# Output biases of a mixture-of-experts kernel: from gate-weighted products in the shared stage to three-row products in the routed units

**Profiler page.** How to read it: one execution, slowest core, us unless ns; L and a number is a source line. 1 busy time by engine, 2 the same in 40 slices (tenths; PEclk the granted TensorE clock), 3 DMA queues, 4 the chain that set the end, 5 groups by cost and what they waited for, 6 DMA issues and landing times.

```text
span 653.0 us, 13545 instructions
## 1 busy us (share of the span) xinstructions
PE 492.1 (75%) x3817; PEld 354.5 (54%) x3817; DVE 525.5 (80%) x1220; ACT 445.8 (68%) x842; POOL 371.3 (57%) x382
## 2 busy tenths in 40 slices
PE   1788407874786999999587878756868999999770
PEld 1333107871433468988475666643433489999560
DVE  4788798886886758999687888874886679999992
ACT  2499997875543668989567588736543589999650
POOL 6000073336877777777577222157767737777773
PEclk9999857896888999999899999976887999999996
DMA  8810000004232544555731222102325235456953
GB/s 280 226 24 2 1 0 1 0 3 149 72 107 90 122 104 88 96 105 106 175 82 55 76 83 80 33 30 74 111 74 126 78 66 101 100 105 133 230 131 136
DMA packets 111962, 59.69 MB, mean 91 GB/s; under 512 B 76538, under 2 KB 101076, under 8 KB 111892
## 3 DMA queue, kind: packets, MB, share of 16 engines
q1 hardware_dynamic: 102804, 40.07, 26.0%
q0 software_dynamic: 9088, 18.76, 9.9%
HBM read 16.27 MB, written 23.90 MB: 62 GB/s over the span
## 4 chain that ended last, share of the span: by engine, by line
PE 29%; issue 22%; DVE 22%; POOL 11%; ACT 9%; DMA 4%; SPq 2%; ACTq 0%; DVEq 0%; POOLq 0%
POOL expert_results L822 6%; PE PC L1413 4%; PE PC L1363 2%; DVE big L2083 2%; PE PC L1364 2%; PE PC L1365 2%; DVE side L2097 2%; PE PA L1200 2%; DMA side<-expert_results 2%; PE PA L1283 2%; POOL routed_rows L772 1%; PE PC L1415 1%; PE PA L1285 1%; PE PA L1284 1%; PE PA L1395 1%
## 5 line engine op out<-in xcount | busy, mean ns | idle before, releaser
L822 POOL DMA_INDIRECT expert_results<-side,DG x156 | 164.3, 1053 | 65.0 <-issue 47.5
L772 POOL DMA_INDIRECT routed_rows<-big,SLQ x128 | 142.8, 1115 | 56.4 <-issue 44.2
L1413 PE MATMUL PC<-W,big 128*128 x624 | 117.6, 275 | 23.6 <-DVE side L2097 23.5
L1103 ACT ACTIVATE SC<-PA,B1T,scl 128x256 f32<-128x256 f32 x208 | 101.1, 582 | 16.0 <-PE PA L1397 10.9
L2086 DVE SCALAR_TENSOR_TENSOR big<-SC,scl,big 128x1024 f16<-128x1024 f32 x78 | 100.2, 1284 | 2.8
L1415 PE MATMUL PC<-W,big 128*128 x468 | 86.7, 220 | 0.0
L1413 PEld LDWEIGHTS PC<-W,big 128*128 128x128 f16 x624 | 58.0, 98 | 35.6 <-issue 29.3
L2083 DVE TENSOR_SCALAR big<-SC,scl 128x1024 f16<-128x1024 f32 x78 | 67.3, 863 | 6.0 <-ACT SC L1103 6.0
L704 POOL TENSOR_TENSOR RS<-VA,halfneg 128x4 f32<-128x4 f32 x24 | 27.3, 1138 | 64.2 <-DVE VA L1678 64.1
L1113 ACT ACTIVATE big<-PC,DG 128x128 f32<-128x128 f32 x156 | 50.6, 392 | 18.1 <-PE PC L1413 13.9
L1103 ACT ACTIVATE SC<-PB,B1T,scl 128x256 f32<-128x256 f32 x104 | 51.0, 597 | 11.4 <-DVE big L2086 9.5
(11 more groups left out here) (287 smaller groups left out, 1200.6 us busy)
## 6 DMA issues: line engine op xcount, KB each, us to landing
big<-PB SPq DMA_DIRECT2D x32, 256.0 KB, 3.3
side<-expert_results SPq DMA_DIRECT2D x16, 512.0 KB
routed_rows<-pad_zeros SPq DMA_DIRECT2D x23, 128.0 KB
expert_results<-side,DG POOLq DMA_INDIRECT x156
X<-n_L_attn_a_hidden_states SPq DMA_DIRECT2D x2, 1024.0 KB, 7.0
W<-in_L_ffn_w SPq DMA_DIRECT2D x1, 2048.0 KB, 8.5
routed_rows<-big,SLQ POOLq DMA_INDIRECT x128, 2.7
out_x<-X SPq DMA_DIRECT2D x8, 256.0 KB, 2.7
```

What stands on the lines that cost most here:

```text
L772: pool.indirect_dma_start(routed, bass.IndirectOffsetOnAxis(ap=SLQ[:, slot, t, c:c + 1], axis=0), XHL[:, slot, t, c, :].bitcast(I32), None ...
L822: pool.indirect_dma_start(results, bass.IndirectOffsetOnAxis(ap=DG[:, k, r, 0:1], axis=0), YT[:, k, r, :], None).then_inc(result_stored[k] ...
L1103: ins = act.activation(HF[:, k % 3, b * RU:(b + 1) * RU], up_out(k, b), ACT.Gelu, scale=INV1, bias=B1T[:, bass.ds(b1_at + b, 1)])
L1413: last = pe.matmul(both, hh, W2[:, :, at], start=(b == 0), stop=(b == HB - 1))
```

**Timings so far.**

| what | value |
| --- | --- |
| time, median of 3 runs | 654.37 us (651.36 to 654.6) |
| profiled execution: time, span | 654.83 us, 653.0 us |
| PE busy | 492.1 us (75%) |
| DVE busy | 525.5 us (80%) |
| ACT busy | 445.8 us (68%) |
| POOL busy | 371.3 us (57%) |
| granted clock, mean | 0.917 |
| PE idle just before L1413 (first down product of a routed unit) | 23.6 us, 23.5 of it ended by DVE L2097 |
| PE L1367, shared bias product | 16 x, 6.2 us busy |
| PE L1348, transposes of the gate parts | 64 x, 6.7 us busy |
| chain that ended last, largest shares | PE 29%, issue 22%, DVE 22%, POOL 11%, ACT 9% |

**Task.**

```python
def ffn(x, gate_w, gate_b, w1, b1, w2, b2, ws1, bs1, ws2, bs2):
    E, K = 8, 2
    xf = x.reshape(-1, 128)
    top_w, top_i = top_k(xf @ gate_w + gate_b, K)
    gw = softmax(top_w)
    combine = (gw[:, :, None] * one_hot(top_i, E)).sum(axis=1)
    out = 0
    for e in range(E):                       # hidden width 512
        h = gelu(xf @ w1[e] + b1[e])
        out = out + combine[:, e:e + 1] * (h @ w2[e] + b2[e])
    shared = gelu(xf @ ws1 + bs1) @ ws2 + bs2
    return out + shared

x = x + lookup(layernorm(x), ...)
x = x + ffn(layernorm(x), ...)               # layer 0 below
x = x + linear_attention(layernorm(x), ...)
x = x + ffn(layernorm(x), ...)               # layer 1 below
```

**Patch.** The gate-weighted bias product, its four transposes, ScalarE's copy, VectorE's split of the gate weights and the three CB steps leave the shared stage. The shared bias bs2 is added by the bias operand of ScalarE's existing copy of the shared sum. An expert's b2, scaled and split in three bf16 parts (24 rows, one store and one load through HBM once to bring them to `B2P`, three partitions), is added in each routed unit by one product per row tile, three rows of ones against the expert's three rows, into the same PSUM bank; the gate weight is then applied to the sum by the step that applies it to the rest. The first down product of the shared stage (group 0) moves ahead of the last gate turns and logits of the stage before; to free its banks, the last gate logits move from ring C to ring B, and some VectorE and ScalarE steps at the seam change places.

```diff
@@ -43,7 +43,7 @@
 RING = 6
-TERMS = ((0, 0), (0, 1), (0, 2), (1, 0), (1, 1), (2, 0))
+TERMS = 3
 
@@ -112,11 +112,20 @@
 
+FIRST_TAIL = (("route", 0), ("route", 1), ("gate", 4), ("gate_turn", 5), ("gate", 5), ("gate_turn", 6), ("gate", 6),
+              ("gate_turn", 7), ("gate", 7))
+
+
 def first_ring(what, g, groups):
 
     if what == "gate":
-        return "A" if g < groups // 2 else "C"
-    return {"gate_turn": "B", "value": "C"}[what]
+        return "A" if g < groups // 2 else "B"
+    return {"gate_turn": "B", "route": "B", "value": "C"}[what]
+
+
+def lin_ring(what, g, groups):
+
+    return "B" if what == "gate" and g >= groups - 2 else LIN_RING[what]
 
@@ -134,10 +143,12 @@
     t = Turns()
-    for n in range(groups + max(lag for lag, _ in FIRST_ORDER)):
+    for n in range(groups):
         for lag, what in FIRST_ORDER:
             if 0 <= n - lag < groups:
                 t.take(what, n - lag, first_ring(what, n - lag, groups))
+    for what, g in FIRST_TAIL:
+        t.take(what, g, first_ring(what, g, groups))
     return t.turn
@@ -150,7 +161,7 @@
                         t.take("route", slot, LIN_RING["route"])
-                t.take(what, n - lag, LIN_RING[what])
+                t.take(what, n - lag, lin_ring(what, n - lag, groups))
     return t.turn
@@ -189,10 +200,11 @@
     WE = (E + 1) * HB * P
-    KB = len(TERMS) * (E + 1)
+    KB = TERMS * E
 
 
     routed = nc.dram_tensor("routed_rows", [E * REGION + SPARE * RU, ROW // 2], I32).ap()
+    bias_terms = nc.dram_tensor("bias_terms", [KB, D], BF16).ap()
     results = nc.dram_tensor("expert_results", [2 * TOK + PADS * RU, D], F32).ap()
...
@@ -551,11 +555,8 @@
                          ws2.rearrange("(h p) d -> p h d", p=P)).then_inc(s["w2_loaded"], 16)
-            for i in range(len(TERMS)):
-                at = i * (E + 1)
-                sp.dma_start(B2A[at:at + E, :], b2).then_inc(s["b2_loaded"], 16)
-                sp.dma_start(B2A[at + E:at + E + 1, :],
-                             bs2.rearrange("(a d) -> a d", a=1)).then_inc(s["b2_loaded"], 16)
+            for i in range(TERMS):
+                sp.dma_start(B2A[i * E:(i + 1) * E, :], b2).then_inc(s["b2_loaded"], 16)
 
@@ -568,6 +569,10 @@
                 if layer == 0:
+                    sp.wait_ge(s["bias_scaled"], 1)
+                    sp.dma_start(bias_terms, B2S[:]).then_inc(s["b2_kept"], 16)
+                    sp.wait_ge(s["b2_kept"], 16)
+                    sp.dma_start(B2P[:], bias_terms.rearrange("(i e) d -> i (e d)", i=TERMS)).then_inc(s["b2_kept"], 16)
                     sp.wait_ge(s["pads_made"], 3)
...
@@ -804,9 +805,8 @@
                     group_root(NG - 2, 1)
-                    scatter(0, 0, 0, (1,))
                     x_scale(NG - 1)
-                    scatter(0, 0, 0, (2,))
+                    scatter(0, 0, 0, (1, 2))
                     group_root(NG - 1, 1)
@@ -1037,9 +1037,9 @@
                     gate_hi(NG - 2)
-                    gate_turn(NG - 2)
                     early_gelu(0)
                     early_gelu(1)
+                    gate_turn(NG - 2)
                     gate_normalise(NG - 1)
@@ -1057,14 +1057,14 @@
                     early_gelu(0)
+                    early_gelu(1)
                     gate_turn(NG - 3)
                     gate_normalise(NG - 2)
                     gate_hi(NG - 2)
-                    early_gelu(1)
+                    early_gelu(2)
+                    gate_turn(NG - 2)
                     gate_normalise(NG - 1)
                     gate_hi(NG - 1)
-                    gate_turn(NG - 2)
-                    early_gelu(2)
                     gate_turn(NG - 1)
@@ -1072,16 +1072,6 @@
                         gap(1)
-
-                def turn_gates(n, h, k):
-                    if k % 2:
-                        return
-                    g, slot = 2 * h + k // 2, k // 2
-                    act.wait_ge(s["cbt_ready"], layer * NG + g + 1)
-                    wait(act, s["y_ready"], layer * NG + g - 1)
-                    act.activation(CT[:, slot, :, :].rearrange("p t c -> p (t c)"),
-                                   PBk[slot][:].bitcast(BF16)[0:KB, 0:GT], ACT.Copy).then_inc(b_read[slot], 1)
-
 
@@ -1089,9 +1079,10 @@
                     wait(act, s["y_turned"], layer * NG + g - 1)
-                    act.activation(YS[:, slot, :], PC[slot][:], ACT.Identity, scale=INV2).then_inc(s["y_copied"], 1)
-
-                steps(act, NA, 4, [(0, shared_gelu), (0, later_gap), (1, turn_gates), (2, copy_sums)], until=1)
+                    act.activation(YS[:, slot, :], PC[slot][:], ACT.Identity, scale=INV2,
+                                   bias=BS2[:]).then_inc(s["y_copied"], 1)
+
+                steps(act, NA, 4, [(0, shared_gelu), (0, later_gap), (2, copy_sums)], until=1)
 
@@ -1287,6 +1278,24 @@
                     shared_up(n, 0, n, early=True)
+
+                def shared_down(n, h, k, early=False):
+                    if k % 2 == 0 or n == 1 and not early:
+                        return
+                    g, slot, m = 2 * h + k // 2, k // 2, layer * NA + n
+                    pe.wait_ge(s["hl_ready"], m + 1)
+                    wait(pe, c_read[slot], used("C", sp_, slot) + h)
+                    o = PC[slot][:]
+                    for b in range(HB):
+                        c = (E * HB + b) * P
+                        hh, hl = HH[:, slot, b, :], HL[:, slot, b, :]
+                        pe.matmul(o, W2H[:, c:c + P], hh, start=(b == 0), stop=False)
+                        pe.matmul(o, W2H[:, c:c + P], hl, start=False, stop=False)
+                        last = pe.matmul(o, W2L[:, c:c + P], hh, start=False, stop=(b == HB - 1))
+                    last.then_inc(s["y_ready"], 1)
+
+                def early_down():
+                    shared_down(1, 0, 1, early=True)
 
@@ -1316,6 +1325,7 @@
                     early_up(2)
+                    early_down()
                     gate_rows_turn(NG - 1)
@@ -1323,49 +1333,19 @@
                     pe.wait_ge(s["w_split"], CHUNKS)
-                    pe.wait_ge(s["bias_scaled"], 1)
                     route(0)
                     early_up(0)
-                    gate_rows_turn(NG - 3)
                     gate_logits(NG - 4)
                     early_up(1)
-                    gate_rows_turn(NG - 2)
+                    gate_rows_turn(NG - 3)
                     gate_logits(NG - 3)
                     early_up(2)
+                    gate_rows_turn(NG - 2)
+                    gate_logits(NG - 2)
+                    early_down()
                     gate_rows_turn(NG - 1)
-                    gate_logits(NG - 2)
                     early_up(3)
                     gate_logits(NG - 1)
-
-                def gate_turn(n, h, k):
-
-                    if k % 2:
-                        return
-                    g, slot = 2 * h + k // 2, k // 2
-                    pe.wait_ge(s["cb_parts"], (2 * layer + g // (NG // 2) + 1) * GATE_STEPS)
-                    wait(pe, b_read[slot], gates_free(layer, g))
-                    for t in range(TPG):
-                        last = pe.transpose(PBk[slot][:].bitcast(BF16)[0:KB, t * P:(t + 1) * P],
-                                            CB6[:, g * TPG + t, :], identb[:])
-                    last.then_inc(s["cbt_ready"], 1)
-
-                def shared_down(n, h, k):
-                    if k % 2 == 0:
-                        return
-                    g, slot, m = 2 * h + k // 2, k // 2, layer * NA + n
-                    pe.wait_ge(s["hl_ready"], m + 1)
-                    wait(pe, c_read[slot], used("C", sp_, slot) + h)
-                    pe.wait_ge(b_read[slot], gates_free(layer, g) + 1)
-                    o = PC[slot][:]
-                    for b in range(HB):
-                        c = (E * HB + b) * P
-                        hh, hl = HH[:, slot, b, :], HL[:, slot, b, :]
-                        pe.matmul(o, W2H[:, c:c + P], hh, start=(b == 0), stop=False)
-                        pe.matmul(o, W2H[:, c:c + P], hl, start=False, stop=False)
-                        pe.matmul(o, W2L[:, c:c + P], hh, start=False, stop=False)
-                    ct = CT[:, slot, :, :].rearrange("p t c -> p (t c)")
-                    last = pe.matmul(o, B2S[:], ct, start=False, stop=True)
-                    last.then_inc(s["y_ready"], 1)
 
@@ -1379,7 +1359,7 @@
                         route(1)
-                    for lag, part in ((0, shared_up), (1, gate_turn), (2, shared_down), (3, shared_turn)):
+                    for lag, part in ((0, shared_up), (2, shared_down), (3, shared_turn)):
                         u = n - lag
@@ -1402,6 +1382,7 @@
                     blocks = [bass.ds(pe.snap(w_at + b * P), P) for b in range(HB)]
+                    bias_at = bass.ds(pe.snap(w_at // HB), P)
                     for r in range(RS_TILES):
@@ -1411,11 +1392,14 @@
                             last = pe.matmul(both, hh, W2[:, :, at], start=(b == 0), stop=(b == HB - 1))
```

(95 more changed lines are left out.)

**Effect.** The edit cost 0.75% of the run time.

The changed kernel took 656.73 us (median of 20 runs, 653.22 to 659.18), the kernel before 652.0 us (median of 20). The ratio is 1.0075, 95% interval 1.0058 to 1.0092: 4.7 us slower, where 14 us (from 654.4 to 668) were forecast.

The account below looks back on a forecast made before the run. TensorE was taken to bound the routed stage, and the shared stage too, with detours over VectorE. A cost of 32 us less a gain of 18 gave +14 us, from 654.4 to 668 us, range 650 to 679.

Parts of the forecast that it names:

- a cost of 32 us in the routed stage: Routed stage, TensorE: two three-row products per unit add 40 us over both layers, of which waits swallow perhaps 8.
- a gain of 18 us in the shared stage: Shared stage: bias products, transposes, gate splits and CB steps removed give 9 us a layer, 18 in all.
- 0.1 at each side: TensorE, routed units: each change of product shape costs about 0.1 us beside streaming, read from the 54-row bias product.
- 8 us of TensorE's 23.6 us of waiting: Routed stage: of 23.6 us TensorE waits ahead of the down products (L1413), the slower pace swallows perhaps 8.
- a gain of 9 us a layer: Shared stage: 5 us from removed TensorE work plus 4 us from gate splits, CB steps and the earlier down product.
- 5 us for the work taken out: Shared stage, TensorE: bias product and transposes cost 0.85 us a group, some six of eight groups on the chain.
- 4 us for waits on the gate splits and the early down product: Shared stage, per layer: both gate splits holding TensorE up, the CB steps and the earlier down product give 4 us more.
- The rival that the forecast named: Routed stage: three rows pass without shape change at 0.055 us each, 5 to 8 us in all, 644 us; faster 0.18.

**Why the forecast had the direction right and the size three times too large.**

The forecast was a cost of 32 us in the routed stage less a gain of 18 us in the shared stage, +14 us; measured were +4.7 us. Both terms were too large, the cost by more.

- **Main cause of the slowdown: the three-row products of the routed units, by their change of shape.** The forecast priced one at 0.26 us, 0.055 for its 128 columns and 0.1 at each side, taken from a 54-row product of the kernel before, and so two a unit at 0.52 us. The trace after shows the pitch of a unit go from 2.63 to 3.15 us. Taking the products out made the kernel 1.1% faster than before instead of 0.75% slower; making them 128 rows deep with zeros, with all else the same, gave a pitch of 2.74 us and a kernel 1.4% faster than before (642.7 us, as without them). The products' presence is nearly free, their shape is not. The Trainium skill, "TensorEngine Tiling (Array Packing)", Key Properties, says that changing the tiling mode, as against the tile, drains TensorE. The trace fits this: the weight load of three rows starts 0.20 us behind the start of the product before it, where a full load starts together with that product, as it does with the products made 128 rows deep. That three rows among full ones are a change of tiling mode is an inference; the rows show only the gap.

- **The step that failed: how much of the 41 us of added work on TensorE (78 units at 0.52) would be swallowed by its waits.** The forecast took 8 us of TensorE's 23.6 us of waiting ahead of the down products and charged 32 us. Taking the products away shows their real cost: 12 us by the repeated runs (10 to 14 by the interval), 15 us by the profiled pair. The wait ahead of the down products is 27.9 us without them and 8.3 us with them, so 19.6 us were swallowed there. The waits are where TensorE waits for VectorE: at the units where VectorE adds loaded results to X in between (before: steps of 3.8 us per unit at the end of layer 1 where the normal pitch is 2.6, one of 11.4 us in layer 0 where the results load landed late), and around unit 9. VectorE keeps its own times there. A step of 3.8 us holds 1.2 us of waiting at a pitch of 2.63 us and 0.7 at 3.16. In layer 0 VectorE begins to add results at 319.6 us before and at 320.0 after, although the routed stage began 10 us earlier; the 11.4 us step became 4.0, and the last six steps of the layer take 24.0 us in place of 28.3. The forecast let most of these waits stand as if they were fixed amounts, where they are the rest up to a fixed time. Doubling the products shows the end of it: 29.6 us more, for 41 us of work, with 0.7 us of waiting left. The profiled pair implies 41 - 15 = 26 us swallowed; the 6 us beyond the 19.6 are of the size of what is shorter outside the units in the trace with the products: 1.7 us ahead of layer 0's gate choice, 1.1 from its last unit to the gate choice of layer 1, 2.8 from there to the routed stage, 1.1 behind the last unit, against 0.5 us more in layer 0 from gate choice to routed stage. The first 1.7 us lie ahead of any such product and so are scatter between executions; in the 2.8 us stretch TensorE spent 17.1 us at 1.2 GHz with the products and 27.3 us without. What caused these differences was not tested.

- **The second step that failed: that a gain of 9 us a layer ahead of the routed stage would reach the end.** Ahead of the routed stage the size was about right: with the products left out, the stretch from VectorE's first step in choosing the gates to the first routed unit was 8.3 us shorter than before in layer 0 and 11.2 in layer 1, 19.5 against the forecast's 18 (in the changed kernel 7.8 and 14.0). But the units of layer 0 then took 5.5 us more from the first to the last, at the same pitch of 2.63 us. The whole kernel got 7 us (1.1%, 0.7 to 1.4%; 8.5 us by the medians). The profiled pair says 14 us, and overstates it: its execution without the products was the fastest of four, and its execution before was slower than each of the twenty timed ones. What was given back in layer 0 comes from a second chain. SyncE's loads behind unit 8 wait for the last row scatter, and GpSimd scatters back to back: 64 scatters at 1.1 us and 0.3 between, in the changed kernel from 149 to 243 us. This chain takes 93.4 to 95.9 us in all six traces. It began 0.9 to 3.4 us sooner than before in the five kernels with the changed shared stage and ended 1.6 to 5.9 us sooner, while the routed stage began 9 to 12 us sooner. In the changed kernel the stage began 10.3 us earlier and met its tenth unit (unit 9) only 4.3 us earlier; the wait there was 3.2 us, with the products left out 7.0, before 0.7. Where TensorE waited there with the changed shared stage, the unit came 7.5 to 8.3 us behind the last scatter, whether the stage had begun at 221.7 or at 224.9 us. With twice the products it did not wait at all: the slower pace had used the wait up. The forecast never set this second chain against TensorE's. In layer 1 the same wait holds SyncE's queue for 8.4 us but TensorE has units enough loaded, and unit 9 comes 9.1 us earlier.

- **How the forecast made up the 9 us.** It took 5 us for the work taken out and 4 us for waits on the gate splits and the early down product. The waits at the turns of the gate parts were larger than that, 15.9 us over both layers, and are gone; but the first down products of the shared stage now wait 20.1 us for VectorE's split of the hidden values. All of TensorE's waits from gate choice to routed stage fell only from 24.8 to 22.6 us in layer 0, so most of the gain there is work taken out and not waiting. The sum came out near for partly other reasons than its terms.

- **The place of the early down product.** The forecast counted it, with the gate splits, into 4 us a layer. With the first down product of the shared stage put back in its place, the kernel took 658.3 us against 656.7, with overlapping intervals, and the routed stage started no later after the gate choice. No gain of it is shown.

- **The rival that the forecast named**, three rows without a change of shape at 644 us, comes close to the kernel with the products made 128 rows deep (642.7 us). It was wrong of three rows.

In sum: -7 for the shared stage and +12 for the products gives the measured +5. The size failed because costs and gains were taken engine by engine from TensorE alone; each was partly bought back by another engine's chain.

**What to carry to other kernels.**

A small product put among full ones is priced by the distance of starts on both of its sides, not by its columns: here 0.26 us for three rows and 0.055 for 128 rows with the same columns, so padding a shallow product in a hot loop with zeros to its neighbours' shape is worth trying (here 642.7 us in place of 656.7). When work is added to the engine that sets the pace, count first how long that engine waits elsewhere in the stage and what ends each wait: waits on an engine that goes on in the meantime are used up before the time grows, and only once. When a stage is to start earlier, look for the second chain that runs beside it (here the row scatters) and for the first consumer that needs its end.

**What the runs showed of the hardware.**

- A three-row bf16 product between full f16 products cost TensorE 0.26 us, 0.2 more than its columns; a 54-row product of 512 columns in the kernel before cost the same 0.2 more (starts 0.31 and 0.32 us apart, full ones 0.22). A bf16 product of full depth among f16 products showed no extra (starts 0.11 and 0.05 us apart), so the type does not matter here. That the penalty would be the same for 3 rows as for 54 was assumed in the forecast, and holds.
- Weights of full depth are loaded under a running full product (load at 280.71 us, in the same hundredth as the start of the product before it), those of the three-row product are not (281.02, the product before it started at 280.82). The Trainium skill, "TensorE: Matmul & The Clock Gate", Part 3, lists that weight loads overlap with products in flight only when their row group differs; here loads of full depth overlap with full-depth products all the same, and the measurement decides.
- GpSimd's scatters of results lasted 1.17 us in the mean in the changed kernel, 1.18 with the first down product put back, 1.05 before, 1.04 without the products, 1.06 with them 128 rows deep and 1.08 with twice as many of three rows. So the number of three-row products does not set it; what does was not tested.
- In the kernel before, TensorE waited 5.49 us for the second gate split of layer 0, until 203.50 us. From 203.3 us on its granted clock was 1.2 GHz for 3.4 us, and full products of 512 columns started 0.43 us apart (205.31 and 205.74) in place of 0.22 at 2.4 GHz (220.49 and 220.71).
